# A fused four-layer fp32 block on one core: the row sums of squares of the first 1024 tokens leave TensorE, and the attention's loop form begins at step 6

### What does this kernel compute?

```python
def _rmsnorm(x):
    return x * jax.lax.rsqrt(jnp.mean(x * x, axis=-1, keepdims=True) + EPS)
def _ada_rmsnorm(x, t, gamma_w, beta_w):
    return gamma * _rmsnorm(x) + beta          # gamma, beta: one row per sequence
...
x = _L0_cond_ref(...)                          # quantised gated MLP
x = x + a_alpha * _attention(_ada_rmsnorm(x, t, ...), W_q, W_k, W_v, W_o)   # 16 heads of 16
x = x + f_alpha * _swiglu(_ada_rmsnorm(x, t, ...), gate_w, hidden_w, out_w, out_b)
x = _L2_cond_ref(...)                          # generated adapter weights
x = _L3_cond_ref(...)                          # layer norm
```

### What does the change do?

The sums of tokens 0 to 1023 are made by the form that the MLP uses, in two batches of 512 tokens (r0 and r1), in attention steps 6 to 8 and in steps 8 to d2; the matmul with ones, and the Ln and Exp, go. The buffers of r0 and r1 are tiles not in use in the attention. `PLAIN = 5` makes steps 6, 7 and 8 plain; they stay written out.

```diff
-    KEPT = 4
-    PEELED = 8
+    PEELED, PLAIN = 8, 5
...
+        r0, r1 = Step(-1, 1, NS), Step(0, 0, NS)
...
-            return not isinstance(s.t, int) or s.t > PEELED
+            return not isinstance(s.t, int) or s.t > PLAIN
...
 GpSimd, attention_body:
+                if s.first_tile(7):
+                    add_rows(r0)
+                if s.last(0):
+                    add_rows(r1)
                 if s.live(0):
...
                 normalise(s, 1)
+                if s.first_tile(8):
+                    power_rows(r0)
...
-            pool.wait_ge(A["ss_ln_done"], 2)
+            pool.wait_ge(S["rows_spread"], 16)
             pool.wait_ge(A["h_ready"], NA)
             mlp_input(nc, pool, core, 0, 0, (0, 1, 2))
...
             normalise(d1, 1)
+            power_rows(r1)
             generator_base()
             residual(d2)
             add_rows(s1)
-            pool.wait_ge(A["ss_ln_done"], KEPT)
+            pool.wait_ge(S["rows_spread"], 32)
...
 TensorE:
-                wait(pe, A["ss_done"], 0 if not s.live(6) else KEPT if plain(s) else min(s.at(5), KEPT))
...
-            def squares(s):
-                if early(s, 5):
-                    pe.wait_ge(A["sq_done"], s.at(5) + 1)
-                    pe.wait_ge(A["sub_done"], PAIRS * s.at(2) + 1)
-                    for d in range(DH):
-                        last = nc.tensor.matmul(bank[3][:, 0:GTA], core["ones"][:], sq[:, d, :], start=d == 0, stop=d == DH - 1)
-                    last.then_inc(A["ss_ready"], 1)
...
                 transposes(s, 1)
-                squares(s)
...
 ScalarE, attention_body (rstd and square, 3 activations per early tile, go):
+                if s.first_tile(8):
+                    move_rows(r0)
+                if s.last(0):
+                    store_rows(r0)
                 take_values(s)
...
-                rstd(s)
-                square(s)
+                if s.first_tile(6):
+                    square_rows(r0)
+                if s.first_tile(8):
+                    square_rows(r1)
+                if s.last(0):
+                    spread_rows(r0)
+                if s.last(1):
+                    move_rows(r1)
...
             gate(s1, 1)
+            store_rows(r1)
             take_transposed(d2, 1)
             gated_high(s1, 1)
             gate(s1, 2)
+            spread_rows(r1)
             output_high(d2)
...
 VectorE, attention_body:
+                if s.first_tile(8):
+                    total_rows(r0)
                 sums(s, 0)
                 sums(s, 1)
                 output_low(s)
+                if s.first_tile(7):
+                    turn_rows(r0)
+                if s.last(0):
+                    turn_rows(r1)
...
             output_low(d1)
+            total_rows(r1)
             gated(s1, 0)
```

More of the change, by code:

```diff
@@ L872, in layers, with row_space @@
         row_sums, rstd_row = own[0][:, 1536:2048], core["rstd_row"]
[L873 to L877, removed]
+        def row_space(squares, sums, small):
+            return dict(squares=squares.rearrange("p (h t) -> p h t", h=DH), sums=sums, turned=squares[:, 0:GTS], parts=small[:, 0:16],
+                        moved=small[0:32, 16:80].rearrange("p (b a) -> p b a", a=4), total=small[0:32, 80:96], rstd=small[0:32, 96:112])
+        early_squares, early_sums = (ap[:].rearrange("p h t -> p (h t)") for ap in (silu, sq))
+        row_spaces = [row_space(early_squares, early_sums, g[:, 1, :]), row_space(early_squares, g[:, 0, :], early_sums)]
+        row_spaces.append(row_space(own[1][:, 3072:4096], row_sums, own[1][:, 3584:4096]))
         wide = core["wide"]
@@ L881, in layers @@
                  "s_ready max_done sub_done exp_done sum_done rec_done norm_done pt_ready pt_done pv_ready ot_hi_done "
-                 "ot_done o_ready ya_done x_done sq_done ss_ready ss_ln_done ss_done base_loaded base_done base_stored").split()
+                 "ot_done o_ready ya_done x_done base_loaded base_done base_stored").split()
         A = {n: sem("a_" + n) for n in names} | core["att_sems"]
@@ L915, in pair_of @@
             return ap[:, 2 * two:2 * two + 2, :].rearrange("p u k -> p (u k)")
-        def early(s, lag):
-            return isinstance(s.t, int) and 0 <= s.t - lag < KEPT
         def plain(s):
-            return not isinstance(s.t, int) or s.t > PEELED
+            return not isinstance(s.t, int) or s.t > PLAIN
         def before_plain(s):
-            return not isinstance(s.t, int) or s.t >= PEELED
+            return not isinstance(s.t, int) or s.t >= PLAIN
         def vector_takes_values(s):
@@ L932, in rows_live, with space @@
         def rows_live(s):
-            return not isinstance(s.t, int) or 1 <= s.t <= NS - 2
+            return not isinstance(s.t, int) or -1 <= s.t <= NS - 2
+        def space(s):
+            return row_spaces[s.t + 1 if isinstance(s.t, int) and s.t < 1 else 2]
         def row_tokens(s):
@@ L1005, in _ @@
                 sp.wait_ge(made_stored[k], 32 * (GEN_CALLS // 2))
-            sp.wait_ge(S["rows_stored"], 16 * (NS - 2))
+            sp.wait_ge(S["rows_stored"], 16 * NS)
             for t in range(4):
@@ L1060, in add_rows @@
                 if rows_live(s):
-                    if s.first_tile(1):
-                        pool.wait_ge(A["ss_ln_done"], KEPT)
[L1063 to L1066, removed]
+                    rows = space(s)
+                    pool.wait_ge(S["rows_squared"], s.at(-1) + 1)
+                    nc.gpsimd.tensor_tensor(rows["sums"].rearrange("p (b j) -> p j b", j=32),
+                                            rows["squares"][:, 0, :].rearrange("p (j b) -> p j b", j=32),
+                                            rows["squares"][:, 1, :].rearrange("p (j b) -> p j b", j=32), ALU.add).then_inc(S["rows_added"], 1)
             def power_rows(s):
                 if rows_live(s):
[L1070 to L1073, removed]
+                    rows = space(s)
+                    pool.wait_ge(S["rows_total"], s.at(-1) + 1)
+                    nc.gpsimd.tensor_tensor(rows["total"], rows["total"], wscale[0:32, 3:4].to_broadcast([32, 16]), ALU.add).then_inc(S["rows_mean"], 1)
+                    pool.wait_ge(S["rows_mean"], s.at(-1) + 1)
+                    nc.gpsimd.tensor_tensor(rows["rstd"], rows["total"], wscale[0:32, 5:6].to_broadcast([32, 16]), ALU.pow).then_inc(S["rows_rstd"], 1)
             def swiglu_body(s):
@@ L1077, in swiglu_body @@
                     t = s.at(0)
-                    pool.wait_ge(S["rows_spread"], 16 * s.at(1))
+                    pool.wait_ge(S["rows_spread"], 16 * s.at(-1))
                     pool.wait_ge(S["hidden_ready"], FC * s.at(1))
@@ L1414, in take_transposed @@
                                          ACT.Copy).then_inc(A["pt_done"], 1)
[L1416 to L1424, removed]
             def take_values(s):
@@ L1507, in square_rows @@
                 if rows_live(s):
-                    act.wait_ge(A["x_done"], 6 if s.first_tile(1) else NA)
+                    act.wait_ge(A["x_done"], 2 * s.t + 4 if isinstance(s.t, int) and s.t < 2 else NA)
                     if s.first_tile(1):
                         act.wait_ge(A["v_ready"], NA)
-                    wait(act, S["rows_stored"], 16 * s.at(1))
+                    if not isinstance(s.t, int) or s.t > 1:
+                        act.wait_ge(S["rows_stored"], 16 * s.at(-1))
                     hold(act, S["passed"])
-                    nc.scalar.activation(row_squares, x[:, :, row_tokens(s)], ACT.Square, scale=D ** -0.5).then_inc(S["rows_squared"], 1)
+                    nc.scalar.activation(space(s)["squares"], x[:, :, row_tokens(s)], ACT.Square, scale=D ** -0.5).then_inc(S["rows_squared"], 1)
             def move_rows(s):
                 if rows_live(s):
-                    act.wait_ge(S["rows_summed"], s.at(1) + 1)
+                    rows = space(s)
+                    act.wait_ge(S["rows_summed"], s.at(-1) + 1)
                     for a in range(4):
-                        ins = nc.scalar.activation(row_moved[:, :, a], row_parts[32 * a:32 * a + 32, :], ACT.Copy)
+                        ins = nc.scalar.activation(rows["moved"][:, :, a], rows["parts"][32 * a:32 * a + 32, :], ACT.Copy)
                     ins.then_inc(S["rows_moved"], 1)
@@ L1524, in store_rows @@
                 if rows_live(s):
-                    act.wait_ge(S["rows_rstd"], s.at(1) + 1)
+                    act.wait_ge(S["rows_rstd"], s.at(-1) + 1)
                     hold(act, S["passed"])
-                    act.dma_start(rstd_row[row_tokens(s)].rearrange("(j b) -> j b", j=32), row_rstd).then_inc(S["rows_stored"], 16)
+                    act.dma_start(rstd_row[row_tokens(s)].rearrange("(j b) -> j b", j=32), space(s)["rstd"]).then_inc(S["rows_stored"], 16)
             def spread_rows(s):
                 if rows_live(s):
-                    act.wait_ge(S["rows_stored"], 16 * s.at(1) + 16)
+                    act.wait_ge(S["rows_stored"], 16 * s.at(-1) + 16)
```

(9 more changed lines are left out.)

### What does the profiler show before the change?

How to read it: one execution, slowest core, us unless ns; L and a number is a source line. 1 busy time by engine, 2 the same in 40 slices (tenths; PEclk the granted TensorE clock), 3 DMA queues, 4 the chain that set the end, 5 groups by cost and what they waited for, 6 DMA issues and landing times.

```text
span 744.5 us, 18084 instructions
## 1 busy us (share of the span) xinstructions
PE 727.9 (98%) x6406; PEld 595.0 (80%) x6406; DVE 518.0 (70%) x806; ACT 361.5 (49%) x721; POOL 411.4 (55%) x408
## 2 busy tenths in 40 slices
PE   8999999999999899999999999999999999999996
PEld 7888888888888799999988777677777767778884
DVE  3977777777789889888895464646655566454467
ACT  4534444344347687878874333233333332322585
POOL 4645645554678888999987533324242423320344
PEclk9999999999999999999999999999999999999999
DMA  8855444444442100000004355577757777769953
GB/s 280 269 110 105 107 120 101 100 109 120 114 73 56 39 10 3 3 0 0 2 4 134 119 155 177 153 233 206 206 174 255 209 221 231 235 169 388 387 175 129
DMA packets 81002, 105.71 MB, mean 142 GB/s; under 512 B 39824, under 2 KB 53296, under 8 KB 80816
## 3 DMA queue, kind: packets, MB, share of 16 engines
q1 hardware_dynamic: 79792, 103.33, 47.1%
q10 hardware_dynamic: 1152, 1.59, 0.8%
HBM read 75.24 MB, written 21.26 MB: 130 GB/s over the span
## 4 chain that ended last, share of the span: by engine, by line
PE 89%; POOL 3%; DVE 3%; issue 2%; DMA 1%; ACT 1%; SPq 0%; DVEq 0%; POOLq 0%; ACTq 0%
PE banks L440 23%; PE banks L1282 22%; PE banks L1312 12%; PE banks L1128 5%; PE banks L1334 4%; PE banks L521 4%; PE banks L1205 3%; PE banks L1163 3%; PE banks L1246 3%; PE banks L1943 2%; PE banks L1187 2%; PE banks L1221 2%; PE banks L1913 2%; PE banks L1935 1%; PE banks L539 1%
## 5 line engine op out<-in xcount | busy, mean ns | idle before, releaser
L620 ACT ACTIVATE gelu<-banks,rstd 128x512 f32<-128x512 f32 x64 | 44.1, 689 | 115.7 <-PE banks L440 114.0
L1664 DVE TENSOR_TENSOR g<-banks,silu 128x512 f32<-128x512 f32 x64 | 44.1, 689 | 77.6 <-PE banks L1282 48.9
L1668 DVE TENSOR_TENSOR g_lo<-g,g_hi 128x512 fp32r<-128x512 f32 x64 | 58.2, 909 | 47.5 <-ACT g_hi L1504 47.5
L1504 ACT ACTIVATE g_hi<-g 128x512 fp32r<-128x512 f32 x64 | 40.4, 631 | 97.3 <-DVE g L1664 96.3
L1498 ACT ACTIVATE silu<-banks 128x512 f32<-128x512 f32 x64 | 38.2, 598 | 98.3 <-PE banks L1282 98.3
L440 PE MATMUL banks<-up_hi,xs_hi 128*128 128x512 f32 x256 | 81.9, 401 | 1.3 <-ACT up_hi L670 1.2
L440 PE MATMUL banks<-up_lo,xs_hi 128*128 128x512 f32 x256 | 79.0, 391 | 0.3 <-DVE up_lo L774 0.2
L440 PE MATMUL banks<-up_hi,xs_lo 128*128 128x512 f32 x256 | 79.2, 391 | 0.0
L1282 PE MATMUL banks<-mlp_in_hi,w_hi 128*128 128x512 f32 x252 | 78.8, 393 | 0.0
L1282 PE MATMUL banks<-mlp_in_lo,w_hi 128*128 128x512 f32 x252 | 78.0, 391 | 0.0
L1282 PE MATMUL banks<-mlp_in_hi,w_lo 128*128 128x512 f32 x252 | 77.8, 390 | 0.0
(11 more groups left out here) (224 smaller groups left out, 1792.4 us busy)
## 6 DMA issues: line engine op xcount, KB each, us to landing
gen_hyper<-in_gen_t SPq DMA_DIRECT2D x32, 512.0 KB, 4.5
gen_made<-base_w SPq DMA_DIRECT2D x64, 256.0 KB, 4.6
adapter_w<-gen_made SPq DMA_DIRECT2D x64, 256.0 KB, 4.4
tokens<-in_x_tok SPq DMA_DIRECT2D x32, 128.0 KB, 2.3
w_stage<-in_w_t SPq DMA_DIRECT2D x32, 128.0 KB, 2.5
tokens_again<-in_x_tok SPq DMA_DIRECT2D x32, 128.0 KB, 2.2
weight_slot<-adapter_w SPq DMA_DIRECT2D x4, 1024.0 KB, 8.8
x_sb<-in_x_t SPq DMA_DIRECT2D x7, 512.0 KB, 5.9
```

What stands on the lines that cost most here:

```text
L620: nc.scalar.activation(gelu[:, j, :], up_bank(s, j, 1)[:, :], ACT.Gelu, scale=rstd0[:, bass.ds(s.at(0), 1)]).then_inc(Z["gelu_done"], 1)
L1504: nc.scalar.activation(gs[0][:, f % 2, :], g[:, f % 2, :], ACT.Copy).then_inc(S["g_hi_done"], 1)
L1664: nc.vector.tensor_tensor(g[:, f % 2, :], chunk_bank(s, f, 1)[:, :], silu[:, f % 2, :], ALU.mult).then_inc(S["g_done"], 1)
L1668: nc.vector.tensor_tensor(gs[1][:, f % 2, :], g[:, f % 2, :], gs[0][:, f % 2, :].bitcast(FP32), ALU.subtract).then_inc(S["g_ready"], 1)
```

### How fast was the old version?

| what | value |
|---|---|
| median of 3 runs | 747.15 us (747.01 to 748.14) |
| the profiled execution, its own time | 746.3 us |
| its span in the trace | 744.5 us |
| PE (TensorE matmul) busy | 727.9 us, 98% |
| DVE (VectorE) busy | 518.0 us, 70% |
| ACT (ScalarE) busy | 361.5 us, 49% |
| POOL (GpSimd) busy | 411.4 us, 55% |
| chain that ended last | PE 89%, POOL 3%, DVE 3%, issue 2% |
| granted TensorE clock | 0.998 of full |

### What did the forecast say?

The prediction took TensorE and GpSimd together to set the attention's pace. GpSimd's lateness 0.8, second add 1.0 and second power 0.2 summed to 2.0 us slower, 749.15 us; it predicted 749.1 us, range 746.0 to 751.0.

### What happened to the run time?

Change in run time: +0.8%.

| | before | after |
|---|---|---|
| median | 747.05 us (6 runs) | 752.86 us (751.44 to 754.73, 6 runs) |
| ratio | | 1.008, 95% interval 1.0062 to 1.0098 |
| profiled execution, its own time | 746.3 us | 753.3 us |
| its span | 744.5 us | 751.5 us |
| PE busy | 727.9 us | 727.6 us |

The change costs 5.8 us, a loss clear of noise. A second set of runs gave 753.29 us, ratio 1.0084 (1.0068 to 1.0101).

The account below looks back on a forecast made before the run.

Parts of the forecast that it names:

- TensorE is saved 0.68 us of matmuls in each of four steps: Attention steps with squares: removing the squares' matmuls frees TensorE 0.68 us in each of four steps, at most 2.7 us.
- an add of 1.5 us and a power of 2.9 us in steps 7 and 8: GpSimd, steps 7 and 8: 4.4 us added against 3.6 us idle in steps 6 to 9, about 0.8 us late after step 9.
- The second add: GpSimd, step 15: 1.5 us added, about 0.5 us fits idle time, the other 1.0 us passes to TensorE at the transposes.
- The second power: GpSimd, after d1's last normalise: 2.9 us; ScalarE waits before its store and a copy TensorE needs, estimated at 0.2 us.
- The way to the other side: Buffers between GpSimd and TensorE absorb the lateness, most of 2.7 us kept: about 745.3 us; chance of over 0.2% faster 0.18.

### Why was the prediction wrong?

The change made the kernel 5.8 us slower, 752.86 against 747.05 us; the prediction said slower by 2.0 us, 749.1 us, with a range up to 751.0. The direction was right. The size was wrong because the largest single cost was not in its sum: it had no term for the ScalarE moves of the row sum, which wait for VectorE.

**The main cause of the loss beyond the forecast: a wait put at the head of an engine's step.** The changed ScalarE begins step 8 of the attention with four small copies ("moves") of the first batch's row sum, and VectorE makes that sum at the end of step 7. ScalarE stands 2.09 us, everything behind it comes late, its copies of the values too, and TensorE is idle for 2.74 us ahead of its output projection, which in the plain form waits for these copies. In both traces of this kernel the granted clock then fell, with a mean of 0.68 and 0.71 of full over 5 us, and step 8 took 14.45 and 14.49 us where the kernel before took 10.74. With only the four moves put further back in the step, it took 11.03 us at full clock, and the kernel 750.49 us in place of 752.86. The wait costs this much only together with the plain form: with steps 6 to 8 in their old form and the moves still at the head, ScalarE stood 2.10 us, but TensorE lost 0.54 us and step 8 took 10.62 us. That kernel was no faster (753.35 us), because in the old form the added work on GpSimd cost more: behind the first add TensorE waited 1.90 us in step 7, behind the first power 2.22 us in step 9, and then the clock fell.

The order on ScalarE is seen in the trace: the matmuls that made the values ended at 288.70 us, and their copies began at 291.81, behind the moves. This agrees with the Trainium skill's "PSUM — Partial Sum Buffer", section "Engine vs sequencer instructions", by which the queues of ScalarE, VectorE and GpSimd are strict FIFO.

The clock is seen in the trace as two levels: pairs of 128x256 matmuls took 0.61 to 0.63 us from 1.2 us after the end of the gap until about 298 us, and 0.39 to 0.41 us ahead of that and later. The Trainium skill's "TensorE: Matmul & The Clock Gate", Part 1, gives 1.2 GHz as the clock's idle state and 2.4 GHz as its busy one. The trace agrees on the two levels and on a fall behind an idle stretch; but with the two powers left out a gap of 2.77 us was followed by full clock, so the gap alone doesn't decide it.

Point by point:

- *TensorE is saved 0.68 us of matmuls in each of four steps, at most 2.7 us, and the sum counts on none of it.* The bound was right, and next to nothing of it reached the end. With the wait and the powers of the first 1024 tokens both taken away, steps 5 to 10 took 64.37 us, against 64.76 before: 0.4 us kept. Step 6, where the plain form begins, took 11.4 us there in place of 10.65, and GpSimd's first add (1.31 us, in step 7) is still there. In the kernel before with the plain form alone, step 6 also took 11.37 us.
- *GpSimd is near its full time, so an add of 1.5 us and a power of 2.9 us in steps 7 and 8 leave it 0.8 us late.* The mechanism is real. The add took 1.31 us, the power 2.90 us. The idle time set against them was read per 10 us and not per step of 10.7 us; read per step, the 0.8 us would be 0.6. With ScalarE's wait moved away, the kernel was 1.6 us behind from step 5 to step 11, twice the 0.8. What failed here is the account of GpSimd by busy and idle time alone: the power delays the next tile's input, ScalarE waits 2.50 us for that, and the queries reach TensorE 1.52 us late. That path goes through ScalarE's order, which the sum left out.
- *The second add costs 1.0 us in step 15 and after.* Measured: from step 11 to 17 the changed kernel took 60.86 us against 59.91, 0.95 us more.
- *The second power costs 0.2 us, by ScalarE's wait ahead of a copy that TensorE needs.* No row stood behind the 0.2 us. ScalarE waited 2.28 us for the power ahead of that copy, where it had waited 1.64 us for TensorE before; with the powers left out the stretch from step 17 to the MLP's first output matmul was 0.44 us shorter.
- *No term for ScalarE's moves.* This is the step that failed, the missing 3.4 us of step 8, of which 1.5 us come back as the power's cost once the wait is gone. The prediction went through what the new operations take on GpSimd and did not ask, for each place where a wait was put, when the awaited result is there.
- *The way to the other side: lateness of GpSimd is absorbed, 745.3 us.* It didn't come about; even with the wait moved away and the powers left out the kernel stayed at 748.40 us.

How the 5.8 us divide: putting the four moves further back gives back 2.4 us, leaving the powers out as well another 2.1 us, and 1.3 us are left. In the other order the powers give 2.8 us and the moves 1.7 us; 1.57 us of the 2.8 are step 8 at full clock in that kernel's one trace, and putting the moves further back brings back the same 1.57 us. So no single split is the right one, and in the total the powers weigh about as much as the wait. The wait stands first because the largest loss of any one step hangs on it and the prediction had nothing for it. Of what is left with both gone, 0.9 us lie in steps 11 to 16, with the second add. Beginning the plain form early is not enough by itself: put alone into the kernel before, it changed the time by 0.06% (-0.03% to 0.16%), at most 1.2 us.

Left open: whether the clock holds after the gap because of the powers' absence or by chance, since there is one such trace. In the changed kernel's traces the MLP and what follows took 347.0 and 347.1 us against 345.7 before. No cause is shown for this: the kernel with the moves further back, which has the same MLP, took 346.0 us there, and the kernel before with the plain form alone 346.4 us, so the difference is of the size of the scatter between traces.

### What carries over to other kernels?

When small operations move into a software pipeline, check for each one where in its engine's order it stands and when the result it waits for is made. Four operations of 0.95 us in all, placed at the head of ScalarE's step and waiting for VectorE's last operation of the step before, held up all that stood behind them, and the step grew by 3.7 us, the fall of the clock included. Ask also what waits for the work behind them: the same wait cost TensorE 2.74 us in one form of the loop and 0.54 us in the other. Count an added operation on a nearly full engine along the whole chain, other in-order engines included, and not by that engine's idle time alone.

### What did the hardware show that was not expected?

- Gaps on TensorE of 2.74 and 2.78 us, in two traces of the changed kernel, were followed by a stretch at 1.2 GHz (mean clock 0.68 and 0.71 over 5 us), and so was one of 2.22 us in the kernel with steps 6 to 8 in their old form (0.66 over 5 us). A gap of 2.77 us, in the kernel without the powers, was followed by full clock. A gap of this length can cost 1.6 us more than itself (step 8: 14.45 against 12.88 us), and not each time.
- The clock did not fall in the gap but after it: in the changed kernel TensorE had worked for 1.2 us again, with pairs of matmuls at 0.39 to 0.41 us, before they took 0.61 us.
- GpSimd's power on 32x16 elements took 2.90 us and the addition on the same 512 elements 0.2 us, while its add of 128x512 elements took 1.3 us. A small shape says little of the price of a power there.
